# Attention: output products one unit later, and heads in another order

## The edit

The head order of the transposed tiles becomes 0, 1, 2, 3. The output products of a unit are issued one unit later, and stand after the second transposed tile and the first maxima tile's two halves. The two transposed tiles and the second maxima tile follow them. The exponentials get four buffers in place of two, and ScalarE copies finished outputs one unit later. In units 4 and 12 both first transposed tiles come ahead of the turn of the outputs.

```diff
--- before.py
+++ after.py
@@ -49,7 +49,7 @@
 HP = 2
 ROWS = P // HP
 HEAD_OF = (2, 0, 3, 1)
-T_ORDER = (2, 0, 1, 3)
+T_ORDER = (0, 1, 2, 3)
 ROW = D + E + 1
 BITS = 30
 COUNTS = 31
@@ -779,9 +779,10 @@
 
     ps = keep.psum
     SB, TB, OB = 0, 4, 7
+    PT = 4
     qst, kst, vgr, in_stack, in_late, values_in = \
         stacks.qst, stacks.kst, stacks.vgr, stacks.landed, stacks.landed_late, stacks.values_in
-    pt = sb("pt", [P, 2, HG, HALF])
+    pt = sb("pt", [P, PT, HG, HALF])
     mx = sb("mx", [P, 2, HG, QT // 2])
     negm = sb("negm", [P, 2, MROWS, HG, QT // 2])
     mrow = sb("mrow", [MROWS * HG * QT // 2, 2, P], F32R)
@@ -995,7 +996,7 @@
                 pe.wait_ge(exp_done, g * (UNITS * HG) + (u + 1) * HG)
                 for j in range(HG):
                     last = pe.matmul(ps[VW * j:VW * j + DH + 1, OB, :], vgr[:, par, kt, j, :],
-                                     pt[:, u % 2, j, :], start=(kt == 0), stop=(kt == QT - 1))
+                                     pt[:, u % PT, j, :], start=(kt == 0), stop=(kt == QT - 1))
                 last.then_inc(pv_done, 1)
 
             def turn_outputs(g, half, last):
@@ -1062,15 +1063,23 @@
                             next(tile)
 
                     next(ahead, None)
-                    if u == TURN_B and not first:
-                        turn_outputs(g, 1, False)
-                    if u == TURN_A:
-                        turn_outputs(g + 1, 0, last)
+                    if u == TURN_A or (u == TURN_B and not first):
+                        next(ahead, None)
+                        if u == TURN_B:
+                            turn_outputs(g, 1, False)
+                        else:
+                            turn_outputs(g + 1, 0, last)
+                        step(0)
+                    else:
+                        step(0)
+                        next(ahead, None)
+                    step(1)
+                    if u > 0:
+                        outputs(g, par, turns, u - 1)
+                    elif not first:
+                        outputs(g - 1, 1 - par, turns, UNITS - 1)
                     next(ahead, None)
-                    step(0)
-                    next(ahead, None)
-                    step(1)
-                    outputs(g, par, turns, u)
+                    step(2)
                     if u == TURN_B:
                         bank_free(pe, g, ("max", 1), last)
                         turn_max(g, 1, TB + BANK[("max", 1)])
@@ -1084,7 +1093,6 @@
                             turned.then_inc(r_slot_t, 1)
                         turn_max(g + 1, 0, TB + BANK[("max", 0)])
                     next(ahead, None)
-                    step(2)
                     step(3)
 
             group(0, 0, 0, True, False)
@@ -1093,6 +1101,7 @@
                 group(i * 2 + 1, 1, i, False, False)
                 group(i * 2 + 2, 0, i + 1, False, False)
             group(GROUPS - 1, 1, GROUPS // 2 - 1, False, True)
+            outputs(GROUPS - 1, 1, GROUPS // 2 - 1, UNITS - 1)
             turn_outputs(GROUPS, 1, True)
 
         @block.scalar
@@ -1115,19 +1124,19 @@
 
             def group(g, first, last):
                 for u in range(UNITS):
-                    if not (first and u < 2):
-
-                        act.wait_ge(pv_done, g * UNITS + (u - 1))
+                    if not (first and u < PT):
+
+                        act.wait_ge(pv_done, g * UNITS + (u - PT + 1))
                     for n, j in enumerate(T_ORDER):
                         if u == TURN_B + 1 and n == HG - 1:
                             rows_of_max(g, 1, TB + BANK[("max", 1)])
                         if u == TURN_A + 1 and n == HG - 1 and not last:
                             rows_of_max(g + 1, 0, TB + BANK[("max", 0)])
                         act.wait_ge(st_ready, g * (UNITS * HG) + (u * HG + n + 1))
-                        act.activation(pt[:, u % 2, j, :], ps[:, TB + BANK[("tile", u * HG + n)], :], ACT.Exp, scale=SCALE).then_inc(exp_done, 1)
-                        if u == 0 and n == 2 and not first:
+                        act.activation(pt[:, u % PT, j, :], ps[:, TB + BANK[("tile", u * HG + n)], :], ACT.Exp, scale=SCALE).then_inc(exp_done, 1)
+                        if u == 1 and n == 1 and not first:
                             copy_outputs(g - 1, 1)
-                        if u == QT and n == 2:
+                        if u == QT + 1 and n == 1:
                             copy_outputs(g, 0)
 
             rows_of_max(0, 0, FIRST_BANK)
```

## The program it belongs to

```python
xn = _layernorm(x)                                   # x: (4, 1024, 256)
q, k, v = split(xn @ Wq + bq), split(xn @ Wk + bk), split(xn @ Wv + bv)   # 16 heads of 16
q, k = _rope(q), _rope(k)
scores = jnp.einsum('bhnd,bhmd->bhnm', q, k) / jnp.sqrt(jnp.float32(d))   # d = 256
weights = jax.nn.softmax(scores, axis=-1)
inter = jnp.einsum('bhnm,bhmd->bhnd', weights, v)
x = x + inter.transpose(0, 2, 1, 3).reshape(b, n, d) @ Wo + bo + ffn(xn)
# ffn: router softmax, top_k tokens of each of 8 experts, gelu MLP, scatter-add
```

## Baseline

| | before |
|---|---|
| median of 3 runs | 1331.25 us (1330.17 to 1337.25) |
| the profiled execution: time | 1333.72 us |
| its span | 1332.1 us |
| TensorE matmul busy | 1217.3 us (91%) |
| VectorE busy | 1020.6 us (77%) |
| ScalarE busy | 759.2 us (57%) |
| mean granted TensorE clock | 0.97 |
| 400 to 500 us: TensorE / VectorE / ScalarE busy | 94.11 / 89.03 / 78.05 us of 100.00 |

### Profiler output for the unedited kernel

One profiled execution on the slowest core, in us unless ns is written; L12 is line 12 of the kernel. 1 busy time (PEld: TensorE's weight loads), 2 busy tenths in 40 slices (PEclk: granted clock), 3 DMA queues, 4 the chain that ended last, 5 costly groups with the idle time before them and its releaser, 6 DMA issues. The chain is left out here.

```text
span 1332.1 us, 24404 instructions
## 1 busy us (share of the span) xinstructions
PE 1217.3 (91%) x7334; PEld 716.3 (54%) x7334; DVE 1020.6 (77%) x1290; ACT 759.2 (57%) x1392; POOL 523.8 (39%) x534
## 2 busy tenths in 40 slices
PE   5977599999999999999999999988899999999997
PEld 4754233333333333333333333326698899899887
DVE  7599777898888888888888888814657557656853
ACT  5655146778787878787878787772423322412320
POOL 2542102667667667664000000004443455355343
PEclk9999568999999999999999999999999999999999
DMA  8356601233122322231111011007623533453422
GB/s 254 69 211 229 185 13 40 70 81 88 56 81 76 87 62 75 76 94 41 44 45 56 25 44 45 1 1 235 218 27 108 130 62 82 118 100 55 108 32 32
DMA packets 113811, 115.12 MB, mean 86 GB/s; under 512 B 39889, under 2 KB 87772, under 8 KB 113760
## 3 DMA queue, kind: packets, MB, share of 16 engines
q1 hardware_dynamic: 90672, 92.86, 23.3%
q0 software_dynamic: 23088, 21.66, 8.8%
HBM read 67.00 MB, written 68.44 MB: 102 GB/s over the span
## 5 line engine op out<-in xcount | busy, mean ns | idle before, releaser
L1145 DVE TENSOR_REDUCE mx<-psum 128x1 f32<-128x1024 f32 x512 | 606.7, 1220 | 83.4 <-PE psum L982 82.2
L1127 ACT ACTIVATE pt<-psum 128x512 f32<-128x512 f32 x1024 | 535.9, 602 | 135.2 <-PE psum L969 130.1
L982 PE MATMUL psum<-kst,qst 48*128 48x512 f32 x1024 | 407.3, 480 | 23.3 <-DVE mx L1145 14.9
L969 PE MATMUL psum<-qst,kst 50*128 50x512 f32 x1024 | 385.6, 455 | 34.2 <-ACT pt L1127 18.3
L969 PEld LDWEIGHTS psum<-qst,kst 50*128 50x128 f32 x1024 | 171.2, 187 | 323.7 <-ACT pt L1127 291.9
L940 POOL DMA_INDIRECT slot_rows<-stage,where x256 | 250.8, 980 | 100.0 <-issue 68.9
L997 PE MATMUL psum<-pt,vgr 128*17 128x512 f32 x2048 | 274.6, 608 | 0.7 <-ACT pt L1127 0.7
L982 PEld LDWEIGHTS psum<-kst,qst 48*128 48x128 f32 x1024 | 172.9, 192 | 57.9 <-DVE mx L1145 39.3
L1511 PE MATMUL psum<-w_high,h_high 128*128 128x256 f32 x512 | 145.0, 283 | 0.0
L1511 PE MATMUL psum<-w_high,h_low 128*128 128x256 f32 x512 | 144.2, 282 | 0.0
L1511 PE MATMUL psum<-w_low,h_high 128*128 128x256 f32 x512 | 143.4, 280 | 0.0
(11 more groups left out here) (141 smaller groups left out, 1235.9 us busy)
## 6 DMA issues: line engine op xcount, KB each, us to landing
w<-in_W SPq DMA_DIRECT2D x16, 1024.0 KB, 6.7
qst<-q_parts SPq DMA_DIRECT2D x192, 64.0 KB
kst<-k_parts SPq DMA_DIRECT2D x192, 64.0 KB
rows<-slot_rows SPq DMA_DIRECT2D x8, 1060.0 KB, 5.7
q_parts<-parts SPq DMA_DIRECT2D x16, 512.0 KB, 2.9
k_parts<-parts SPq DMA_DIRECT2D x16, 512.0 KB, 2.8
vgr<-values SPq DMA_DIRECT2D x16, 272.0 KB, 3.0
stage<-xrow POOLq DMA_DIRECT2D x32, 132.5 KB, 2.5
```

The costliest lines, as they stand in the source:

```text
L969: pe.matmul(ps[:, TB + BANK[("tile", u * HG + n)], :], kst[rows, par, j % HP, kt // 4, kt % 4 * P:(kt % 4 + 1) * P], qst[rows, par, half, ...
L982: last = pe.matmul(ps[:, SB + 2 * (slot_of(s) % 2) + half, :], qst[rows, par, qt // 4, j % HP, qt % 4 * P:(qt % 4 + 1) * P], kst[rows, par ...
L1127: act.activation(pt[:, u % 2, j, :], ps[:, TB + BANK[("tile", u * HG + n)], :], ACT.Exp, scale=SCALE).then_inc(exp_done, 1)
L1145: dve.tensor_reduce(mx[:, qt // 4, j, qt % 4:qt % 4 + 1], ps[:, SB + 2 * (slot_of(s) % 2):SB + 2 * (slot_of(s) % 2) + 2, :] .rearrange("p ...
```

## Measured

The edit cost 0.88% of the run time.

| | before | after |
|---|---|---|
| median of 14 runs each | 1331.26 us (1327.43 to 1343.12) | 1342.86 us (1336.62 to 1354.45) |
| ratio after / before | | 1.0088, interval 1.0064 to 1.0113 |
| profiled execution / its span | 1333.72 / 1332.1 us | 1336.89 / 1335.3 us |
| TensorE busy | 1217.3 us | 1230.0 us |
| ScalarE exponentials busy; idle ahead of them | 535.9; 135.2 us | 534.1; 171.9 us |

The kernel became slower by 0.9%. Executions of one kernel differ by up to 1.4% (1328.10 to 1346.70 us in 31 runs of the kernel before) with the mean TensorE clock that they were granted (0.95 to 0.98), so the two profiled executions, 3.2 us apart, are a worse measure of the change than the medians. Between 260 and 820 us, in the attention stage, the granted clock is 1.00 in both profiles, and there the traces can be compared to a few hundredths of a microsecond.

The account below looks back on a forecast made before the run. The prediction took a TensorE and ScalarE loop of 2.60 us per ordinary unit as the bound. About 6 us for 31 turns plus 1 us for the last products, less scatter, gave +5 us: 1336 us, range 1322 to 1346.

Parts of the forecast that it names:

- Ordinary units do not change: Attention stage: the loop of TensorE and ScalarE keeps its steps, only tile names shift, so ordinary units stay at 2.60 us.
- The later products remove no wait: Output products: the fourth tile had already waited for the same exponential, so later products and four buffers remove little.
- strongest way to a faster kernel: Ordinary units: if the products' wait is real, they fall to say 2.48 us, kernel about 1302 us; chance of faster 0.16.
- Row halves: Attention stage: the pairs already stood in both row halves before the change; no size given.
- The turns: 31 or so units with a turn: 0.1 to 0.2 us more there, about 0.1 us in the next unit.
- The sum: Whole kernel: about 6 us from turns, 1 us from the last products, less some scatter in gaps, +5 us.
- the last products: The output products issued last were to add 1 us to the kernel.
- scatter in gaps: Whole kernel: an amount taken off the added time, leaving +5 us.

## Looking back

### Why the prediction had the cause right, and its sum too small

**Main cause of the measured outcome.** The kernel is 0.9% slower (ratio 1.0088, 1.0064 to 1.0113, 11.6 us between the medians) mainly because two units in eight got longer: the one in which TensorE transposes finished outputs and the one behind it, in which it transposes maxima. The first went from 3.69 to 3.84 us and the second from 2.81 to 2.90 us, together 0.24 us at each of 31 such pairs of units, 7.4 us of the 8.2 ± 0.9 us that the change costs at one granted clock; ordinary units stayed at 2.60 us, and the one unit in eight with a copy of finished outputs on ScalarE at 2.76. With only these two places of transposition put back, and all the rest of the change kept, eight units took 22.28 us against 22.48 us changed and 22.24 us before.

**Ordinary units do not change: right, and for the reason given.** I had said that such a unit is closed by a loop: output products 0.98 us, then the first transposed tile, its exponential and the fourth tile that needs its bank 1.19 us, then 0.43 us to the products. The new order renames the tiles but leaves four pairs of matmuls between two output groups and three banks in rotation. The unit measured 2.60 us before and after. With exponentials of 256 columns in place of 512 in the changed kernel it fell to between 2.38 and 2.56 us, and one run of the kernel took 1299.38 us, some 40 us less than the changed kernel at the same granted clock, which shows the exponential in the loop. That three banks are what ties the fourth tile to the first is read from the code and the rows; no run had a fourth bank. The page Perfetto Trace Analysis of the Trainium skill (Optimization Strategy) says that the same gap repeating on the engine that should be saturated can mean too little SBUF or PSUM for the next tile. TensorE has such a gap ahead of the fourth tile, 0.21 us in the unit at 457.60 us of the changed kernel, ended by the exponential that empties a PSUM bank, and the trace agrees so far; for the exponentials' SBUF buffers it doesn't, where four in place of two gave nothing (22.25 against 22.24 us for eight units).

**The later products remove no wait: right.** They waited for an exponential for which the fourth tile, ahead of them in TensorE's order, had waited already. With only the products, and the copies of finished outputs, one unit later and four exponential buffers, eight units took 22.25 us against 22.24, and the 29.0 us that the profile puts down to products waiting for ScalarE between 300 and 770 us became 35.3 us. My strongest way to a faster kernel, 1302 us, rested on this wait being real, and it fell.

**Row halves: right.** TensorE's rows are used in two halves, two heads in each. Before the change each matmul of 48 or 50 rows in an ordinary unit already had a partner in the other half. In the changed kernel the partners start within 0.01 us of each other, both at 459.77 us for one pair, and so did they before, at 407.12 and 407.13 us for another. The page TensorE: Matmul & The Clock Gate of the Trainium skill (Why this matters for your kernels) states that matmuls in different row groups run concurrently; the trace agrees, but there was no unpaired work in ordinary units for the new order to win.

**The turns: right in kind, and near in size.** I had estimated 0.1 to 0.2 us in the unit with the outputs' transposes and 0.1 us in the next, and the traces have 0.15 and 0.09. The first has mostly the cause that I named: the transposes, which had filled a wait for VectorE, now come behind a tile that starts 1.19 us after the first one because it waits for its bank, and end so late that the maxima tile starts 0.17 us after VectorE is done (465.97 against 465.80), where it was 0.05 us before. Moved back alone, they give 0.12 us; the other 0.03 us stay open. In the second I had said that the first tile of the next unit waits too, and it does. The transposed maxima now take one of the three banks between the first and the second tile behind the products, so the third tile waits for the first exponential (1.18 us) and the fourth follows 0.34 us later; before, the fourth was the one that waited. With the maxima's transpose moved back alone the unit is 2.81 us again.

**The sum: too small.** I took 0.2 us times 31, about 6 us, added 1 us for the last products and then took off 2 us for scatter in gaps, to +5 us. The turns alone are 0.24 times 31, 7.4 us, so that term was 1.4 us short. The deduction was the larger miss and had no ground: between 270 and 845 us every stretch of eight units, from one transposing of outputs to the next, is within 0.03 us of 22.24 before and of 22.48 after. Compared at one granted clock, the change costs 8.2 ± 0.9 us. The two profiled executions give the same 8.2 us: 7.1 from the second transposing of outputs to the last, and 1.1 behind the last, where the last products now stand. That these 1.1 us are all theirs is not shown; the kernel with later products alone was 1.1 ± 1.1 us slower. The other 3.4 us of the 11.6 were not settled. They may be the clock: at 9 us for 0.01, they are a mean granted clock 0.004 lower, which is an estimate, and the clocks of the runs of before in that series are not listed. I had reckoned with no part of the clock at all.

**The forecast as a whole.** The measured 1342.86 us lies within the range of 1322 to 1346 us, near its upper end, and 7 us above the 1336 us forecast. Of the three outcomes I had given the most chance, 0.46, to a time within 0.5% of before, and that did not come; slower had 0.38.

### What to carry to other kernels

Write the order of the in-order engine as a ring and follow one loop through it, from an instruction over the engine that frees its buffer to the next instruction that needs it. If a new order has the same number of steps around that loop, only the names have moved; here the period stayed at 2.60 us, with two more exponential buffers too. Then look at the rare units: work that had been put into a wait costs what of it reaches past that wait once it is moved behind another one, here 0.12 us of transposes that take about 0.6 (465.39 to 465.97).

### What the runs showed of the hardware that I had not expected

The granted clock of TensorE fell in some executions at the end of the attention stage, though TensorE was busy for 33.36 of the 35 us before that. This table of stretches is from the changed kernel with the transposes of the outputs put back (busy us of TensorE's matmuls, its weight loads, VectorE, ScalarE and GpSimd, then the granted clock):

```profile
820.00:845.00 25.00, 24.16 (x151) 9.35 (x151) 22.19 (x23) 19.36 (x39) 0.00 (x0) 1.00 0.00 1
845.00:880.00 35.00, 33.36 (x201) 12.19 (x199) 23.76 (x27) 27.02 (x55) 0.00 (x0) 1.00 0.01 2
880.00:895.00 15.00, 13.77 (x47) 3.15 (x45) 0.00 (x0) 8.87 (x17) 0.00 (x0) 0.53 0.00 0
```

and this one of the kernel before, in an execution where the clock held:

```profile
880.00:895.00 15.00, 13.19 (x76) 4.00 (x75) 0.68 (x2) 11.66 (x24) 0.00 (x0) 1.00 0.00 1
```

By 880 us the last group has no maxima tiles left, so TensorE runs fewer matmuls than in the middle of the stage. At a clock of 0.53, nearly all of the stretch at 1.2 GHz, its units took 4.04 us in place of 2.6, and only 47 matmuls fit where 76 did. The profiled executions of the kernel with the maxima's transpose put back and of the kernel before with only the products later show the same fall at the same place (0.51 and 0.50). In the latter, whose order is else that of before, the last two distances between transposes of outputs are 27.02 and 16.77 us, against 21.32 and 10.43 us in the kernel before, whose clock held: 12.0 us more. That is about the distance between the two kinds of runs of the kernel before (medians 1331.36 and 1341.82 us, above and below a mean clock of 0.970). The fall is thus not tied to the change, and it hides differences of this size unless the clock is looked at for each run. What lets the clock fall in one execution and not in another, no run shows.
